# Attention scores of tiles 4 to 15 copied from PSUM to SBUF, three banks in turn, and new instruction lists on every engine

## The chip, the core and the metric

The kernel runs on one core of one Trainium2 chip. The metric is the device time of one execution in microseconds (us), as the median of a few runs. The core has five instruction streams that work side by side and wait for each other by semaphores: TensorE (PE in the profile; PEld is its weight load), VectorE (DVE), ScalarE (ACT), GpSimd (POOL) and SyncE (SP, which here issues nearly all DMAs).

## What is computed

A gated cross-attention block followed by a gated feed-forward block with quantised weights and activations. There are 4 batches of 512 rows, 512 wide.

```python
qp = ctx @ Wq.T + bq ;  kp = ctx @ Wk.T + bk          # ctx: (4, 512, 128)
scores = (qp @ kp.T) * 128**-0.5 * layernorm(x)        # 512 x 512 for each batch
x = x + tanh(g_xattn) * softmax(where(mask, -inf, scores))
# feed-forward: every linear has its weights rounded to -1, 0, 1 (one scale for a matrix)
# and its activations rounded to whole numbers (one scale for a row)
h = layernorm(x)
x = x + tanh(g_ffn) * qlinear(silu(qlinear(h, w_gate)) * qlinear(h, w_up), w_down)
```

The feed-forward is 512 to 2048 and back.

## The kernel before

The 2048 rows are 16 tiles of 128 rows (`t` from 0 to 15, four for each batch). The order of every engine's work is a hand-written list of calls: `up(0, 0)` in the list of TensorE is the first chunk of the up-projection of tile 0. An engine takes its list strictly in order, and each call waits on semaphores for what it needs.

What a tile passes through, with the names in the lists:

- `project_q(b)`, `project_k(b)` (L962, L970): queries and keys of batch `b`, one float32 matmul of 512 columns each, into PSUM; `q_copy`, `k_copy` bring them into `qT` and `kT` in SBUF. They need the batch's context (`load_ctx`).
- `score(t)` on TensorE (L980): one float32 matmul of 512 columns, which the trace shows as two records. `score(t)` on VectorE (L1300) then multiplies the scores, read from PSUM, by the centred x and writes `probs`, of which there are four slots (`NP`). So VectorE's `score(t)` must wait until tile `t - 4` has left its slot.
- `mask_and_max`, `exp`, `residual1`, `stats2`, `centre`, `absmax_x`, `quantise_x`: softmax, first residual, layer norm and rounding to float16 whole numbers. `centre`, `quantise_x` and `residual1` are dealt out over VectorE, ScalarE and GpSimd by strings such as `CENTRE_BY` (V, A, P).
- `transpose_x(t)`: tiles 0 to 3 are transposed by TensorE (L990), later ones by DMA.
- `gate(t, n)`, `up(t, n)`, `down(t, quarter)` (L1012, L1028, L1048): four float16 matmuls of 512 columns each, called a group here. There are 64 groups of each kind, 192 in all. `silu`, `product`, `absmax_hidden`, `inverse_hidden`, `quantise_hidden` and `transpose_hidden` lie between up and down; `residual2` and `store` end a tile.

The weights come in 12 pieces of 1 MiB, `load_w(m, n)` with m = 0 (gate), 1 (up), 2 (down). The scale of a matrix needs all four pieces: `weight_abs` sums absolute values (one gate piece goes by `magnitude` on VectorE and `magnitude_sum` on TensorE), `weight_sum` adds over partitions, `weight_scale` on VectorE makes the inverse scale. Only then can `weight_round(m, n)` and `weight_bound(m, n)` make the ternary piece that `gate(0, n)` or `up(0, n)` waits for.

PSUM has eight banks: two for gate (pG), three for up (pU), two for down (pD), and pA. So `gate` of one chunk waits for the `silu` two chunks before, `up` for the `product` three chunks before, `down` for the `residual2` two tiles before. Where scores go is this:

```python
score_banks = [*pU, pA]
...
bank = score_banks[min(t, TILES - 1)]
if t >= TILES - 1:
    wait_pA(pe, "s", t)
```

Tiles 0 to 2 use the up banks, and all from tile 3 on share pA. `wait_pA` holds `score(t)` on TensorE until VectorE has read the scores of the tile before. So the scores of tiles 8 to 15 stand far down TensorE's list, among the groups.

Of the kernel before, what the change touches and what calls it, by code (L numbers as in the profile page):

```python
# [1786 lines left out]
```

## Time and profile before

| | |
|---|---|
| median of 3 runs | 215.94 us (215.91 to 216.05) |
| profiled execution | span 214.6 us, from the first to the last instruction |
| what lies around the span | 215.94 - 214.6 = 1.3 us |
| TensorE busy | 200.7 us (94%) |
| VectorE busy | 183.7 us (86%) |
| ScalarE busy | 115.9 us |
| GpSimd busy | 100.2 us |

The page gives busy time by engine, a strip of 40 slices of the span, the chain of work that ended last, and groups of instructions by line. A busy share is a mean over the whole span: the strip shows that TensorE is at 6 to 8 tenths in the first seven slices (to 37 us) and at 9 or more in nearly all later ones. Which stage waits, and for what, is read from the timeline of that stage.

### The profile page before, as it was taken

What the parts mean: (1) busy time and instruction counts of PE and PEld (TensorE: products, weight loads), DVE (VectorE), ACT (ScalarE), POOL (GpSimd) and SP (SyncE); (2) the same over time, 40 slices, a digit from 0 to 9 for tenths busy, and PEclk for the clock granted to TensorE, in tenths of its full rate; (3) what the DMA queues carried; (4) which work ended last, traced back from release to release, by engine and by line L of the source; (5) the groups of instructions that cost most, each with busy time, mean ns of one, the idle gap of its engine ahead of it and who ended that gap; (6) DMA issues with size and microseconds to landing.
All of it is one profiled execution on the core that took longest, in us unless ns stands there. A gap on an engine that the chain in (4) does not pass through costs nothing.

```text
span 214.6 us, 2898 instructions
## 1 busy us (share of the span) xinstructions
PE 200.7 (94%) x862; PEld 90.5 (42%) x862; DVE 183.7 (86%) x378; ACT 115.9 (54%) x161; POOL 100.2 (47%) x152
## 2 busy tenths in 40 slices
PE   8766876999999999999999999999999999999993
PEld 7322322444443444444444444444444444444441
DVE  0898979999999999999999989979999899259921
ACT  2169789899599773396062354945243231334320
POOL 2437798934798955779632004427253019100000
PEclk9999579999999999999999999999999999999999
DMA  6999990189907153065236115308751932293692
GB/s 194 423 418 414 403 414 8 24 310 433 389 22 74 28 97 75 0 125 98 56 66 124 28 21 150 98 0 101 224 95 26 229 64 53 42 234 117 124 221 98
DMA packets 47360, 32.84 MB, mean 153 GB/s; under 512 B 40944, under 2 KB 41072, under 8 KB 45808
## 3 DMA queue, kind: packets, MB, share of 16 engines
q1 hardware_dynamic: 47200, 32.51, 53.1%
q10 hardware_dynamic: 144, 0.13, 0.5%
q8 instruction: 7, 0.11, 0.2%
q14 instruction: 9, 0.07, 0.1%
HBM read 18.48 MB, written 4.19 MB: 106 GB/s over the span
## 4 chain that ended last, share of the span: by engine, by line
PE 71%; DMA 11%; ACT 6%; POOL 5%; SPq 3%; issue 2%; DVE 1%; POOLq 0%
PE pD L1048 26%; PE pG L1012 22%; PE pU L1028 19%; DMA stage_b<-in_L_ffn_w_up 10%; PE pA L980 4%; POOL x L544 2%; ACT up_w L730 2%; ACT probs L753 2%; POOL probs L541 1%; DMA xqT<-xq 1%; SPq L388 1%; ACT up_w L736 1%; SPq L383 1%; ACT hid L786 1%; SPq L375 1%
## 5 line engine op out<-in xcount | busy, mean ns | idle before, releaser
L786 ACT ACTIVATE hid<-pG,act_g 128x512 f32<-128x512 f32 x64 | 42.9, 684 | 49.9 <-PE pG L1012 41.6
L1012 PE MATMUL pG<-gate_w,xqT 128*128 128x512 f16 x256 | 62.3, 379 | 2.1 <-ACT kT L749 1.8
L1028 PE MATMUL pU<-up_w,xqT 128*128 128x512 f16 x256 | 61.4, 379 | 0.0
L1048 PE MATMUL pD<-down_w,stage_b 128*128 128x512 f16 x256 | 60.2, 379 | 0.0
L1379 DVE TENSOR_TENSOR hid<-pU,hid 128x512 f32<-128x512 f32 x64 | 42.3, 682 | 8.4 <-ACT hid L786 6.3
L1012 PEld LDWEIGHTS pG<-gate_w,xqT 128*128 128x128 f16 x256 | 24.7, 98 | 33.6 <-issue 4.5
L1028 PEld LDWEIGHTS pU<-up_w,xqT 128*128 128x128 f16 x256 | 24.9, 98 | 31.7 <-issue 1.7
L1048 PEld LDWEIGHTS pD<-down_w,stage_b 128*128 128x128 f16 x256 | 25.0, 98 | 30.6 <-issue 0.6
L608 POOL TENSOR_SCALAR stage_b<-hid,inv 128x1024 f16<-128x1024 f32 x11 | 14.2, 1295 | 19.7 <-DVE inv L1397 19.7
L1388 DVE TENSOR_REDUCE am<-hid 128x1 f32<-128x1025 f32 x16 | 19.4, 1210 | 0.1
L1384 DVE TENSOR_REDUCE hid<-hid 128x1 f32<-128x1024 f32 x16 | 19.2, 1203 | 0.0
L793 ACT ACTIVATE stage_b<-hid,inv 128x1024 f16<-128x1024 f32 x12 | 13.6, 1143 | 9.2 <-DVE inv L1397 9.2
L753 ACT ACTIVATE probs<-probs,negb,rstd 128x512 f32<-128x512 f32 x16 | 12.8, 804 | 8.5 <-POOL negb L525 8.5
L980 PE MATMUL pA<-kT,qT 128*128 128x512 f32 x26 | 14.4, 636 | 0.8 <-DVE probs L1300 0.8
L601 POOL TENSOR_SCALAR out_scale<-den,act_e,down_k 128x1 f32<-128x1 f32 x16 | 5.8, 372 | 19.5 <-DVE den L1394 19.5
L571 POOL TENSOR_TENSOR xs<-den,resd 128x2 f32<-128x2 f32 x8 | 2.2, 279 | 22.3 <-DVE resd L1352 22.1
L1408 DVE SCALAR_TENSOR_TENSOR stage_b<-pD,out_scale,stage_b 128x512 f32<-128x512 f32 x8 | 6.0, 749 | 6.6 <-PE pD L1048 6.3
L1307 DVE CUSTOM_DVE_ANT_0 probs<-probs,mask_u 128x512 f32<-128x512 f32 x16 | 10.6, 689 | 0.0
L1346 DVE TENSOR_REDUCE am<-probs 128x1 f32<-128x512 f32 x16 | 10.5, 672 | 0.0
L541 POOL TENSOR_SCALAR probs<-probs,rsum,tanh_g 128x512 f32<-128x512 f32 x11 | 8.5, 770 | 3.1 <-DVE rsum L1313 3.1
L563 POOL TENSOR_SCALAR xq<-probs,inv 128x512 f16<-128x512 f32 x8 | 7.2, 902 | 3.6 <-DVE inv L1363 3.4
L544 POOL TENSOR_TENSOR x<-probs,x 128x512 f32<-128x512 f32 x6 | 8.2, 1373 | 0.5
(106 smaller groups left out, 243.6 us busy)
## 6 DMA issues: line engine op xcount, KB each, us to landing
stage_a<-in_L_ffn_w_gate SPq DMA_DIRECT2D x4, 1024.0 KB, 11.4
stage_b<-in_L_ffn_w_up SPq DMA_DIRECT2D x4, 1024.0 KB, 17.4
stage_a<-in_L_ffn_w_down SPq DMA_DIRECT2D x4, 1024.0 KB, 11.5
stage_b<-in_x SPq DMA_DIRECT2D x2, 1024.0 KB, 12.0
out<-x SPq DMA_DIRECT2D x8, 256.0 KB, 2.4
out<-stage_b SPq DMA_DIRECT2D x8, 256.0 KB, 2.2
ctx_s<-in_ctx SPq DMA_DIRECT2D x4, 256.0 KB, 10.2
x<-in_x SPq DMA_DIRECT2D x2, 512.0 KB, 5.2
```

What stands on the lines that cost most here:

```text
L544: pool.tensor_tensor(xt(t), probs_t, xt(t), ALU.add).then_inc(x2_pool, 1)
L608: pool.tensor_scalar(out16, part, inv2[:, t:t + 1], 1.0, ALU.mult, ALU.mult).then_inc(hq_pool, 1)
L753: act.activation(probs[:, t % NP, :], probs[:, t % NP, :], ACT.Exp, scale=rstd1[:, t:t + 1], bias=negb[:, t:t + 1], accum_out=sums[:, t:t ...
L786: act.activation(hid[:, t % NH, n * 512:(n + 1) * 512], pG[c % NG][:, :], ACT.Silu, scale=act_g[:, t:t + 1]).then_inc(silu_done, 1)
L793: act.activation(out16, part, ACT.Identity, scale=inv2[:, t:t + 1]).then_inc(hq_act, 1)
L980: pe.matmul(bank[:, :], qT[:, b % NQ, j * P:(j + 1) * P], kT[:, b % NQ, :], start=True, stop=True)\
L1012: ins = pe.matmul(pG[c % NG][:, :], xqT[:, t // TILES % 2, t % TILES, k, :], gate_w[:, n, k, :], start=k == 0, stop=k == KD - 1)
L1028: ins = pe.matmul(pU[c % NU][:, :], xqT[:, t // TILES % 2, t % TILES, k, :], up_w[:, n, k, :], start=k == 0, stop=k == KD - 1)
L1048: ins = pe.matmul(pD[t % ND][:, :], hidT[:, t % 2, k, :], down_w[:, k // KD, k % KD, :], start=k == 0, stop=k == KI - 1)
L1379: dve.tensor_tensor(part, pU[c % NU][:, :], part, ALU.mult).then_inc(prod_done, 1)
L1384: dve.tensor_reduce(hid[:, t % NH, I:I + 1], hid[:, t % NH, 0:1024], AX.X, ALU.max, apply_absolute_value=True).then_inc(am2_part, 1)
L1388: dve.tensor_reduce(am2[:, t:t + 1], hid[:, t % NH, 1024:I + 1], AX.X, ALU.max, apply_absolute_value=True).then_inc(am2_done, 1)
```

## The change

1. The scores of tiles 4 to 15 go into pU[1], pU[2] and pA in turn. A new call `park(t)` copies each one into a place in SBUF that is free at the time: tiles 4 to 7 into the fourth slot of `hid`, 8 to 11 into the context buffers, 12 to 15 into `qT` and `kT` of batches 0 and 1. ScalarE does eleven of the copies, VectorE that of tile 12. VectorE's `score(t)` reads the copy in place of PSUM. `score(t)` on TensorE waits for the copy three tiles back, no longer for VectorE's `score` of the tile before.
2. Every list is ordered anew, the loads too: the first gate piece is now the first load, ahead of x and the context.
3. Work is dealt out anew. `quantise_hidden` on VectorE goes from 9 to 3, on ScalarE from 12 to 13, on GpSimd from 11 to 16; `weight_round` on VectorE from 2 to none, ScalarE 3 to 4, GpSimd 7 to 8; `quantise_x` on VectorE 5 to 1, ScalarE 3 to 5, GpSimd 8 to 10; `centre` on ScalarE 8 to 5, GpSimd 4 to 7.
4. New waits that follow from the places: `silu(3, 0)` for VectorE's `score(7)`, `up` chunks 1 and 2 for the last copies, `weight_sum(1)` for `copy_xT(1)`. `transpose_x(1)` goes through pD[0] in place of pU[0].

```diff
-        score_banks = [*pU, pA]
+        score_banks = [*pU, pA] + [[pU[1], pU[2], pA][t % 3] for t in range(T - TILES)]
+        parked_home = {4: hid[:, 3, 0:S], 5: hid[:, 3, S:2 * S], 6: hid[:, 3, 2 * S:3 * S], 7: hid[:, 3, 3 * S:4 * S],
+                       8: ctx_s[:, 0, :], 9: ctx_s[:, 1, :], 10: ctx_s[:, 2, :], 11: ctx_s[:, 3, :],
+                       12: qT[:, 0, :], 13: kT[:, 0, :], 14: qT[:, 1, :], 15: kT[:, 1, :]}
...
-        CENTRE_BY = 'VPAAVAPAAPVAAVPA'
-        QUANTISE_BY = 'VPPPPPPPAPVAVVAV'
+        PARK_BY = 'AAAAAAAAVAAA'
+        CENTRE_BY = 'PPPAVPAAAVVPPVAP'
+        QUANTISE_BY = 'PPPPPPPAAPPAVAPA'
...
-        SIGN_BY = ['VQQQ', 'QXQX', 'QXVQ']
+        SIGN_BY = ['QQQQ', 'QXQX', 'XXQQ']
...
# SyncE
+            load_w(0, 0)
+            load_x(0)
             load_ctx(0)
-            load_x(0)
+            load_ctx(1)
             load_x(1)
-            load_ctx(1)
             load_masks()
+            load_w(0, 1)
+            load_ctx(2)
             load_w(0, 2)
-            load_w(0, 0)
-            load_w(0, 1)
+            load_x(2)
             load_w(0, 3)
+            load_w(1, 0)
             load_ctx(3)
...
# ScalarE
+            def park(t):
+                wait_parkable(act, t)
+                act.activation(parked_home[t], score_banks[t][:, :], ACT.Identity).then_inc(parked_act, 1)
...
+                    if t == 3:
+                        act.wait_ge(scored, 2 * TILES)
...
# TensorE, score(t)
-                bank = score_banks[min(t, TILES - 1)]
-                if t >= TILES - 1:
-                    wait_pA(pe, "s", t)
+                bank = score_banks[t]
+                if t == TILES - 1:
+                    pe.wait_ge(q_ready[0], 1)
+                elif TILES <= t < TILES + 3:
+                    pe.wait_ge(scored, t - 2)
+                elif t >= TILES + 3:
+                    wait_parked(pe, t - 3)
...
# VectorE, score(t)
-                bank = score_banks[min(t, TILES - 1)]
-                dve.wait_ge(score_done, t + 1)
+                if t < TILES:
+                    dve.wait_ge(score_done, t + 1)
+                    scores = score_banks[t][:, :]
+                else:
+                    wait_parked(dve, t)
+                    scores = parked_home[t]
```

TensorE, from `gate(0, 0)` to the first `up`, before. L1012 is `gate`, L980 `score`, L947 `weight_sum`, L990 `transpose_x`, L1028 `up`.

```order
L1012 MATMUL pG0<-gate_w,xqT 128x512 x4
L980 MATMUL pA<-kT,qT 128x512
L947 MATMUL pD0<-abs_part,ones 128x5
L1012 MATMUL pG1<-gate_w,xqT 128x512 x4
L990 MATMUL pD1<-ident,xq16 128x128 x4
L1012 MATMUL pG0<-gate_w,xqT 128x512 x4
L1012 MATMUL pG1<-gate_w,xqT 128x512 x4
L980 MATMUL pA<-kT,qT 128x512
L990 MATMUL pD1<-ident,xq16 128x128 x4
L1012 MATMUL pG0<-gate_w,xqT 128x512 x4
L1012 MATMUL pG1<-gate_w,xqT 128x512 x4
L1028 MATMUL pU0<-up_w,xqT 128x512 x4
```

The two scores here are those of tiles 6 and 7; those of tiles 8 to 15 all come after the first `up`. The same place after the change, from `score(12)` on (L1049 is `gate`, L1017 `score`, L981 `weight_sum`, L1027 `transpose_x`, L1066 `up`):

```order
L1017 MATMUL pA<-kT,qT 128x512
L1017 MATMUL pU1<-kT,qT 128x512
L1049 MATMUL pG0<-gate_w,xqT 128x512 x4
L1049 MATMUL pG1<-gate_w,xqT 128x512 x4
L981 MATMUL pD0<-abs_part,ones 128x5
L1017 MATMUL pU2<-kT,qT 128x512
L1049 MATMUL pG0<-gate_w,xqT 128x512 x4
L1017 MATMUL pA<-kT,qT 128x512
L1049 MATMUL pG1<-gate_w,xqT 128x512 x4
L1049 MATMUL pG0<-gate_w,xqT 128x512 x4
L1027 MATMUL pD1<-ident,xq16 128x128 x4
L1066 MATMUL pU0<-up_w,xqT 128x512 x4
```

All scores now stand ahead of the first `up`; seven gate groups stand ahead of it where there were six, and one transposition of x where there were two.

GpSimd, from its first `quantise_x` on to the first rounded up piece, before. L563 is `quantise_x`, L541 and L544 `residual1(2)`, L594 `weight_round`, L549 and L552 `std2`, L571 and L575 `gate_scales`.

```order
L563 TENSOR_SCALAR xq16<-probs,inv1 128x512
L541 TENSOR_SCALAR probs<-probs,rsum,tanh_g 128x512
L544 TENSOR_TENSOR x01<-probs,x01 128x512
L594 TENSOR_SCALAR gate_w<-stage_a,winv 128x2048 x2
L549 TENSOR_SCALAR ve2<-mv2 128x2
L552 TENSOR_TENSOR esd2<-ve2,halves 128x2
L571 TENSOR_TENSOR xs<-den1,resd2 128x2
L575 TENSOR_SCALAR act_g<-xs,nws 128x2
L594 TENSOR_SCALAR gate_w<-stage_a,winv 128x2048
L563 TENSOR_SCALAR xq16<-probs,inv1 128x512 x2
L594 TENSOR_SCALAR up_w<-stage_b,winv 128x2048
```

After the change, from the end of `residual1(2)` (L565 is `quantise_x`, L597 `weight_round`, L559 `centre(2)`, L514 to L520 `rstd(2)`):

```order
L565 TENSOR_SCALAR xq16<-probs,inv1 128x512 x2
L597 TENSOR_SCALAR gate_w<-stage_a,winv 128x2048 x2
L573 TENSOR_TENSOR xs<-den1,resd2 128x2
L577 TENSOR_SCALAR act_g<-xs,nws 128x2
L559 TENSOR_SCALAR probs<-x01,mv2 128x512
L597 TENSOR_SCALAR gate_w<-stage_a,winv 128x2048
L551 TENSOR_SCALAR ve2<-mv2 128x2
L554 TENSOR_TENSOR esd2<-ve2,halves 128x2
L597 TENSOR_SCALAR gate_w<-stage_a,winv 128x2048
L514 TENSOR_SCALAR ve1<-mv1 128x4
L517 TENSOR_TENSOR rstd1<-ve1,halves 128x4
L520 TENSOR_SCALAR nrstd1<-rstd1 128x4
```

The next row there is the round of the first up piece, and `quantise_x(2)` and `quantise_x(3)`, which stood ahead of it, follow it. All four gate pieces are rounded on GpSimd, where VectorE did the first.

ScalarE at its start, before (L725 is `tanh_gains`, L749 `k_copy`, L753 `exp`, L730 `weight_abs`, L744 `q_copy`):

```order
L725 ACT_TABLE_LOAD
L725 ACTIVATE tanh_g<-params_s 128x2
L749 ACTIVATE kT<-pG0,params_s 128x512 x2
L753 ACTIVATE probs,sums<-probs,negb,rstd1 128x512 x2
L730 ACTIVATE gate_w,abs_part<-stage_a 128x2048 x3
L744 ACTIVATE qT<-pG1,bqs 128x512
```

And after (L744 is `weight_abs`, L763 `k_copy`, L758 `q_copy`, L767 `exp`, L772 `park`):

```order
L744 ACT_TABLE_LOAD
L744 ACTIVATE gate_w,abs_part<-stage_a 128x2048
L763 ACTIVATE kT<-pG0,params_s 128x512
L758 ACTIVATE qT<-pG1,bqs 128x512
L763 ACTIVATE kT<-pG0,params_s 128x512
L739 ACTIVATE tanh_g<-params_s 128x2
L744 ACTIVATE gate_w,abs_part<-stage_a 128x2048
L767 ACTIVATE probs,sums<-probs,negb,rstd1 128x512 x2
L772 ACTIVATE hid<-pU1 128x512
```

Two weight pieces are now summed ahead of the first two `exp`, and the copies of the scores follow them.

## Rows read from the trace of the kernel before

**Rows 1.** The page, busy us (share of the span) and instructions by engine.

```profile
PE 200.7 (94%) x862; PEld 90.5 (42%) x862; DVE 183.7 (86%) x378; ACT 115.9 (54%) x161; POOL 100.2 (47%) x152
```

**Rows 2.** Windows: stretch, its us, busy us of PE, PEld, DVE, ACT, POOL, clock, DMA.

```profile
21.30:34.70 13.40, 9.50 (x22) 3.25 (x23) 11.38 (x29) 11.12 (x17) 11.56 (x15) 0.75 0.83 336
34.70:46.60 11.90, 11.61 (x55) 5.27 (x56) 11.73 (x31) 11.04 (x13) 7.68 (x10) 1.00 0.34 112
90.00:120.00 30.00, 30.00 (x137) 13.60 (x135) 29.44 (x60) 15.49 (x26) 16.23 (x23) 1.00 0.44 84
```

**Rows 3.** The chain that ended last: start us, us, what.

```profile
118.09 0.86 PE pA L980 x2
...
197.50 13.83 PE pD L1048 x64
211.33 0.03 issue
211.36 0.75 DVE stage_b L1408
```

**Rows 4.** Timeline of PE: start us, us, what, idle before and its releaser.

```profile
34.73 1.02 PE L1012 MATMUL pG<-gate_w,xqT 128*128 128x512 f16 x4 [1.84 <-ACT kT L749]
...
43.11 1.89 PE L1028 MATMUL pU<-up_w,xqT 128*128 128x512 f16 x8
...
49.16 1.02 PE L980 MATMUL pA<-kT,qT 128*128 128x512 f32 x2
...
66.86 1.04 PE L1012 MATMUL pG<-gate_w,xqT 128*128 128x512 f16 x4 [0.17 <-DMA xqT<-xq]
```

**Rows 5.** Timelines of PE and ACT, three waits that a load ended.

```profile
8.03 1.13 PE L962 MATMUL pG<-ctx_s,params_s 128*128 128x512 f32 x2 [1.16 <-DMA ctx_s<-in_ctx]
...
19.23 1.91 ACT L730 ACTIVATE gate_w<-stage_a 128x2048 f16<-128x2048 f32 x1 [0.44 <-DMA stage_a<-in_L_ffn_w_gate]
...
28.27 1.91 ACT L730 ACTIVATE up_w<-stage_b 128x2048 f16<-128x2048 f32 x1 [0.95 <-DMA stage_b<-in_L_ffn_w_up]
```

**Rows 6.** Windows of 1 us, PE alone: stretch, us, PE busy, clock, DMA.

```profile
20.00:21.00 1.00, 0.00 (x0) 1.00 1.01 418
...
22.00:23.00 1.00, 1.00 (x3) 0.57 0.95 360
23.00:24.00 1.00, 1.00 (x2) 0.50 1.04 387
...
29.00:30.00 1.00, 0.53 (x1) 1.00 1.09 451
```

**Rows 7.** Timelines of ACT and DVE: the first exp, the first quantise_x.

```profile
13.30 0.81 ACT L753 ACTIVATE probs<-probs,negb,rstd 128x512 f32<-128x512 f32 x1 [0.85 <-POOL negb L525]
...
25.10 0.49 DVE L1340 TENSOR_SCALAR xq<-probs,inv 128x512 f16<-128x512 f32 x1
```

**Rows 8.** Timeline of POOL: centre(1), the first rounds, the next quantise_x, rstd(2).

```profile
20.82 0.69 POOL L557 TENSOR_SCALAR probs<-x,mv 128x512 f32<-128x512 f32 x1
...
28.56 3.91 POOL L594 TENSOR_SCALAR gate_w<-stage_a,winv 128x2048 f16<-128x2048 f32 x2
...
37.23 1.36 POOL L563 TENSOR_SCALAR xq<-probs,inv 128x512 f16<-128x512 f32 x2 [0.41 <-DVE inv L1363]
...
40.63 0.51 POOL L512 TENSOR_SCALAR ve<-mv 128x4 f32<-128x4 f32 x1
...
42.66 0.21 POOL L518 TENSOR_SCALAR nrstd<-rstd 128x4 f32<-128x4 f32 x1
```

**Rows 9.** Groups by line and shape, ACT, POOL and DVE: busy, mean ns, idle before.

```profile
L744 ACT ACTIVATE qT<-pG,bqs 128x512 f32<-128x512 f32 x3 | 2.0, 675 | 1.3 <-PE pG L962 1.3
...
L608 POOL TENSOR_SCALAR stage_b<-hid,inv 128x1024 f16<-128x1024 f32 x11 | 14.2, 1295 | 19.7 <-DVE inv L1397 19.7
...
L1403 DVE TENSOR_SCALAR stage_b<-hid,inv 128x1024 f16<-128x1024 f32 x9 | 6.7, 759 | 0.1
```

**Rows 10.** Timeline of DVE, two residual1 (both inputs in SBUF).

```profile
17.10 1.13 DVE L1323 SCALAR_TENSOR_TENSOR x<-probs,rgate,x 128x512 f32<-128x512 f32 x1
...
26.72 0.73 DVE L1323 SCALAR_TENSOR_TENSOR x<-probs,rgate,x 128x512 f32<-128x512 f32 x1
```

More of the change, by code:

```diff
@@ L619, in _ @@
             pool.wait_ge(consts, 3)
+            mask(0)
             rstd(0)
-            mask(0)
-            mask(1)
+            rstd(1)
             exp_bias(0)
             valid_sums(0)
+            mask(1)
+            exp_bias(1)
             residual1(1)
-            rstd(1)
+            centre(0)
+            valid_sums(1)
             centre(1)
-            exp_bias(1)
             std2(0)
-            valid_sums(1)
+            residual1(2)
+            quantise_x(0)
             quantise_x(1)
-            residual1(2)
+            weight_round(0, 0)
@@ L657, in _ @@
-            quantise_hidden(0, 0)
-            quantise_hidden(1, 1)
-            centre(6)
-            mask(2)
-            mask(3)
+            weight_round(2, 2)
             std2(3)
-            weight_round(2, 0)
-            quantise_x(6)
-            quantise_x(7)
-            weight_round(2, 3)
             scale_out(0)
             scale_out(1)
+            quantise_hidden(1, 1)
+            up_scales(1)
+            mask(3)
+            quantise_x(6)
+            gate_scales(3)
+            weight_round(2, 3)
@@ L683, in _ @@
             std2(4)
-            std2(5)
+            quantise_hidden(4, 1)
             quantise_x(9)
             gate_scales(4)
+            residual1(10)
+            residual1(11)
+            scale_out(4)
+            scale_out(5)
+            centre(11)
+            up_scales(3)
             up_scales(4)
-            scale_out(4)
+            std2(5)
+            quantise_x(10)
+            quantise_hidden(6, 1)
+            scale_out(6)
             gate_scales(5)
@@ L883, in _ @@
             silu(9, 3)
-            exp(12)
-            exp(13)
-            exp(14)
-            exp(15)
+            quantise_x(11)
             silu(10, 0)
@@ L1617, in _ @@
             stats2(11)
-            stats1(12)
-            centre(10)
-            product(7, 0)
-            quantise_hidden(5, 0)
-            score(12)
-            inverse_std2(4)
-            product(7, 1)
-            product(7, 2)
+            product(7, 3)
+            residual2(3)
+            product(8, 0)
+            product(8, 1)
+            reciprocal_scale(3)
+            reciprocal_scale(4)
+            inverse_std2(5)
+            centre(10)
+            absmax_hidden(6, 1)
+            stats1(12)
@@ L1662, in _ @@
+            inverse_hidden(8)
+            product(10, 3)
             stats2(12)
-            product(10, 0)
-            product(10, 1)
-            product(10, 2)
-            quantise_hidden(7, 0)
-            product(10, 3)
-            inverse_hidden(8)
-            residual1(13)
+            residual1(14)
             stats2(13)
-            residual2(5)
+            centre(13)
             absmax_x(12)
-            centre(13)
-            absmax_hidden(9, 0)
-            product(11, 0)
```

775 lines of the change are left out of this document (393 added, 382 removed).

## The prediction, before the changed kernel was run

> **What bounds the kernel now.** I began with busy time by engine. TensorE is busy for 94% of the span, VectorE for 86% [rows 1], so the first question is where TensorE's 14 us of idle time lie. The windows show it: from 21.3 to 34.7 us TensorE is busy for 9.5 of 13.4 us at a mean clock of 0.75, from 34.7 to 46.6 for 11.6 of 11.9, and from 90 to 120 for the whole 30 us [rows 2]. The timeline agrees. `gate(0, 0)` starts at 34.73 after a wait, and after that the only wait that I find worth a name is 0.17 us ahead of `gate(4, 0)` at 66.86 [rows 4]. The chain of work ends with 64 down matmuls that take 13.83 us without a gap, then one `residual2` from 211.36 [rows 3].
>
> So there are two stages. Until about 43 us the kernel is bound by the chain that prepares the first tiles and the weights. From the first `up` at 43.11 [rows 4] to the last matmul at 211.33 [rows 3] it is bound by TensorE's own work, and what ends later is 214.6 - 211.3 = 3.3 us of residual and store. The sum of the second stage proves it. A group takes 13.83 / 16 = 0.864 us [rows 3]. Six gate groups stand ahead of the first `up`, so 186 of 192 follow it: 160.7 us. Eight scores of 0.86 us [rows 3] (tile 8 is that at 49.16 [rows 4]) are 6.9 us. Together 167.6 of the 168.2 us between 43.11 and 211.33.
>
> From this it follows what the change can be worth. Work that is moved ahead of the first `up` is gained in full, as far as the first `up` doesn't come later and TensorE stays without gaps behind it.
>
> **What leaves the stretch without gaps.** All eight scores of tiles 8 to 15 now stand ahead of the first `up`: -6.9 us. Seven gate groups stand ahead of it in place of six: -0.9. The transposition of tile 3 now stands behind it: four transposes, which I put at +0.2, a quarter of a group for each 128 columns in place of 512. Together -7.6 us.
>
> **When the first `up` starts.** This is the term that I can bound only roughly, and it decides. I follow the chain.
>
> (a) Loads. Three waits give the rate. The context of batch 1, at 8.03 us, ends the first 1.5 MiB; the last gate piece, at 19.23, the first 6; the second up piece, at 28.27, the first 9.5 [rows 5]. That is 0.39 to 0.40 MiB a us, with data flowing from about 4.0 us on. With the first gate piece ahead of everything, the context of batch 0 is complete after 1.75 MiB: 4.0 + 1.75 / 0.395 = 8.4 us.
>
> (b) TensorE then has nothing between its warming matmuls, which end near 4.8, and 8.4 us. In the trace its clock fell to 0.50, which is 1.2 GHz, at about 22.4 us, after it had done nothing from 19.2 to 21.3, and it was back at 1.00 (2.4 GHz) by 29 us, with TensorE busy again in between [rows 6]. The idle stretch now, 3.6 us, is longer than that one of 2.1, so I expect the clock to be low when the first projections start. Three projections at 1.7 instead of 0.86 us cost up to 2.6 us; I take 1.4, as the first score also waits for VectorE's statistics of x. If it stays up, the 1.4 us fall away.
>
> (c) The first `exp` started at 13.30 [rows 7]. Now it needs scores read at 14.0 and 15.7 us and two tiles masked by 17.0, and on ScalarE it stands behind `weight_abs(0, 1)`, whose piece lands at 4.0 + 4.0 / 0.395 = 14.1 and which then takes 1.9. I get 17.5 us, 4.2 later; without the low clock 16.1.
>
> (d) From the first `exp` to the first `quantise_x` it took 25.10 - 13.30 = 11.8 us [rows 7]. I take the same, so `quantise_x(0)` starts at 29.3. The gate scale comes in time for it: the last gate piece lands at 4.0 + 7.25 / 0.395 = 22.4, its sum on ScalarE is done near 26, `weight_scale(0)` near 29.
>
> (e) GpSimd then works without a pause up to the first up piece. In the trace it took 28.56 to 40.63 us, less 0.41 idle, for two rounds, `std2`, `gate_scales`, a third round, two `quantise_x` and a fourth round: 11.7 [rows 8]. Now a fifth round (1.96, half of the pair [rows 8]), `centre(2)` (0.69 [rows 8]) and `rstd(2)` (40.63 to 42.87, 2.2 [rows 8]) stand in that chain: 16.5. So the first up piece is rounded at 45.8. `quantise_x(2)`, moved behind it, adds 0.68 (half of 1.36 [rows 8]), and its transposition 0.3. The first `up` starts at 46.8, 3.7 us later than before. TensorE has time for what stands ahead: seven gate groups and four scores, 9.5 us, from about 33.
>
> Bounds of this term: +2.0, if the clock stays up and the chain (d) is shorter by the second centre that VectorE no longer does; +5.7, if VectorE holds up each of the five rounds by 0.4 us, which is what one `residual1` there lost next to GpSimd (1.13 against 0.73 us [rows 10]).
>
> **The copies.** Eleven copies on ScalarE cost what reading a PSUM bank into SBUF costs there: 0.675 us for `q_copy` [rows 9], 7.4 us in all, spread from 19 to 46 us. They stand between `weight_abs` pieces that arrive one in 2.5 us and take 1.9 to 2.1; so ScalarE falls behind by some of them, and the last of its work that the first `up` depends on, `weight_abs(1, 4)`, must end ahead of `weight_scale(1)`, needed at 43.8 for the fifth round. I get 37 to 39 us: covered by 5 us. If the cover is gone, each further copy costs 0.6 us. VectorE's copy of tile 12 is one read of a bank in place of none, under 0.8 us.
>
> **The reads from SBUF.** VectorE's `score` had one operand in PSUM; now both are in SBUF. A `residual1` on VectorE, which has both inputs in SBUF, took 1.13 us while GpSimd worked, and 0.73 another time [rows 10]. Two of the twelve scores, those of tiles 6 and 7, stand where TensorE soon waits, just ahead of the first products; by this row they cost 0 to 0.8 us together, and I take 0, since TensorE has up to three chunks in its up banks before it needs a product. The Trainium skill states in "SBUF — State Buffer", section "Who interferes with whom", that a VectorE instruction with two SBUF inputs and a GpSimd instruction that reads SBUF exclude each other for the whole instruction. By that rule the two could wait out a whole round each, and the sum would be up to 3.9 us more.
>
> **Behind the first `up`.** VectorE loses six `quantise_hidden` of 0.759 us [rows 9], two rounds and four `quantise_x`, about 9 us of 183.7; it was at 29.4 of 30 us between 90 and 120 [rows 2], so without this relief it could not follow TensorE, which now wants the same products 3% sooner. GpSimd gains five `quantise_hidden` of 1.295 us [rows 9] and some 6 us more; it was at 16.2 of 30 us there [rows 2]. I cost this redealing at nothing; cover is the idle time of GpSimd and ScalarE in that window. `gate(4, 0)` needs `quantise_x(4)` on GpSimd and a DMA transposition; it waited 0.17 us before [rows 4], and as it now stands at nearly the same time after the first `up`, less one score and one group, it may wait 0 to 2 us. `load_x(4)` now stands between transpositions in SyncE's list, and 1 MiB at the rate of (a) is 2.5 us, in front of `transpose_x(5)`, which is wanted eight groups (6.9 us) after `gate(4, 0)`: I take 0, bound 1. The new waits (`silu(3, 0)`, `up` chunks 1 and 2) are for things done some us before; behind `silu(3, 0)` on ScalarE stand the absolute sums of the down weights, so a late `score(7)` would cost there first.
>
> **Sum.** 214.6 - 7.6 + 3.7 = 210.7 span, and 1.3 around it: **212.0 us**.
>
> **Rivals.**
>
> *VectorE and GpSimd hold each other up.* `score(6)` and `score(7)` on VectorE stand ahead of the first products while GpSimd rounds up pieces, 1.96 us each (half of the pair [rows 8]). If one or both wait for a whole round, the products come 2 to 3.9 us late, TensorE waits for their banks, and the time is 213.9 to 215.9; by the 0.4 us of rows 10 it would be 212.4 to 212.8. Against it speaks that two rounds would have to be in the way of two scores that stand three instructions apart. The whole-instruction wait is the rule of the Trainium skill's page "SBUF — State Buffer" quoted above; rows 10 show 0.4 us of it.
>
> *Slower: the clock stays low through the scores.* Ahead of `gate(0, 0)` TensorE has eight projections, twelve scores and four magnitude matmuls, 24 x 0.86 = 20.6 us. At 1.2 GHz they take 41.3, from 8.4 to 49.7; seven groups and four scores later the first `up` is at 59, and the time 224. It decides from a first `up` later than 43.1 + 7.6 = 50.7 us. For it: short waits lie between these matmuls, and the clock stayed low for 6 us when such waits lay between them [rows 6]. Against it: with three banks in turn they wait less than before.
>
> *The change doesn't shorten anything*: freed time of TensorE becomes waits for VectorE, which had 0.6 us to spare in 30 [rows 2]. Then 215.5 to 216.4.
>
> *Better:* the clock doesn't fall and the chain (d) is shorter; first `up` at 43 to 44.8, time 208.2 to 210.
>
> **How the numbers follow.** The forecast (first `up` at 45 to 48.5 us, few waits behind) gets 0.58 and spans 210 to 213.9; the better case 0.12; the two blocking each other 0.12; no change 0.04; slower 0.14. A measurement of this kernel tells 0.2%, 0.4 us, from no change. So faster 0.82, same 0.04, slower 0.14. The range reaches from 208.6, into the better case, to 215.9, the end of the blocking rival, and leaves out the slower case and a little of the better one.
>
> **What would show it.** Right: the first `up` at 45 to 48.5 us; no score behind it; TensorE's windows from there on full; first `exp` near 17.5; a low clock at 8 to 12 us; the last matmul ending 160.6 us after the first `up` starts (168.2 less 7.6), or up to 2 us more. Wrong: gaps of TensorE behind VectorE's products at 48 to 66 us (the blocking rival), a low clock beyond 20 us (the slower one), or ScalarE, with its copies, as what the weight scales wait for.

## The result, and the profile after

The changed kernel takes 223.7 us (median of 4 runs, 222.2 to 225.25), the kernel before beside it 216.0 us (215.91 to 216.05). The ratio is 1.0356, 95% interval 1.0308 to 1.0405. It is slower. I had predicted 212.0 us, with a range of 208.6 to 215.9 and a chance of 0.14 for slower.

The page of the changed kernel answers to [rows 1]: TensorE has nearly the same work in a span of 220.4 us in place of 214.6, and GpSimd has 13.5 us more.

```profile
PE 203.1 (92%) x862; PEld 91.1 (41%) x862; DVE 180.8 (82%) x367; ACT 123.5 (56%) x173; POOL 113.7 (52%) x163
```

TensorE's timeline tells most of it (start us, us, what, and in brackets the idle time before and what ended it). It answers to [rows 4] and to the first row of [rows 5]; L995 is the projection of q, L1003 of k, L1027 `transpose_x`, L1066 `up`, L1049 `gate`, L1085 `down`.

```profile
8.34 2.05 PE L995 MATMUL pA<-ctx_s,params_s 128*128 128x512 f32 x2 [3.58 <-DMA ctx_s<-in_ctx]
10.18 1.92 PE L1003 MATMUL pG<-ctx_s,params_s 128*128 128x512 f32 x2
11.89 1.31 PE L995 MATMUL pG<-ctx_s,params_s 128*128 128x512 f32 x2
...
49.06 0.40 PE L1027 MATMUL pD<-ident,xq 128*128 128x128 f16 x4 [3.03 <-POOL xq L565]
49.65 1.56 PE L1066 MATMUL pU<-up_w,xqT 128*128 128x512 f16 x4 [0.19 <-issue]
51.00 1.91 PE L1049 MATMUL pG<-gate_w,xqT 128*128 128x512 f16 x4
52.70 1.38 PE L1066 MATMUL pU<-up_w,xqT 128*128 128x512 f16 x4
53.92 1.03 PE L1049 MATMUL pG<-gate_w,xqT 128*128 128x512 f16 x4
...
83.54 1.34 PE L1066 MATMUL pU<-up_w,xqT 128*128 128x512 f16 x4 [2.90 <-DMA xqT<-xq]
84.67 1.91 PE L1049 MATMUL pG<-gate_w,xqT 128*128 128x512 f16 x4
86.38 1.61 PE L1085 MATMUL pD<-down_w,stage_b 128*128 128x512 f16 x4
87.82 1.03 PE L1066 MATMUL pU<-up_w,xqT 128*128 128x512 f16 x4
```

Read three things here. The first `up` starts at 49.65, where [rows 4] had 43.11; ahead of it TensorE waits 3.03 us for `quantise_x(2)`. `up(5, 0)` waits 2.90 us at 80.6 to 83.5 for the transposed x of tile 5; before, the longest such wait was 0.17. And behind both waits the groups take longer. From 49.65 to 53.92 three groups go by; at 0.864 us each [rows 3] that is 2.59 us, and it takes 4.27, so 1.7 us are lost. From 83.54 to 87.82 three groups take 4.28: again 1.7.

The windows give the reason (stretch, its us, busy us of PE, PEld, DVE, ACT, POOL, granted clock, DMA): the clock falls behind each of the two waits, to 0.75 and to 0.57 as a mean of 4 us. At 1.00 it is 2.4 GHz, at 0.50 it is 1.2.

```profile
48.00:52.00 4.00, 2.75 (x11) 1.20 (x12) 3.64 (x4) 1.90 (x2) 4.00 (x4) 0.75 0.26 63
52.00:56.00 4.00, 4.00 (x20) 1.76 (x19) 4.00 (x7) 1.97 (x2) 2.24 (x3) 0.82 1.06 424
...
84.00:88.00 4.00, 4.00 (x12) 1.48 (x11) 2.86 (x8) 1.17 (x2) 3.90 (x5) 0.57 0.31 63
```

GpSimd's timeline answers to [rows 8]. L565 is `quantise_x`, L597 `weight_round`, L514 the first instruction of `rstd(2)`, which ends at 46.4. It doesn't pause by more than 0.2 us from 30.26 to the end of the first up piece at 48.33, 18.1 us.

```profile
30.26 1.35 POOL L565 TENSOR_SCALAR xq<-probs,inv 128x512 f16<-128x512 f32 x2
31.59 4.88 POOL L597 TENSOR_SCALAR gate_w<-stage_a,winv 128x2048 f16<-128x2048 f32 x2
...
44.29 0.70 POOL L514 TENSOR_SCALAR ve<-mv 128x4 f32<-128x4 f32 x1
...
46.36 1.97 POOL L597 TENSOR_SCALAR up_w<-stage_b,winv 128x2048 f16<-128x2048 f32 x1
48.31 1.79 POOL L565 TENSOR_SCALAR xq<-probs,inv 128x512 f16<-128x512 f32 x2
50.08 2.40 POOL L597 TENSOR_SCALAR up_w<-stage_b,winv 128x2048 f16<-128x2048 f32 x1
```

The pair of rounds took 3.91 us in [rows 8] and takes 4.88. On VectorE one row stands out, `mask_and_max(6)`, which lies beside the last round above. Other ones of this line take 0.7.

```profile
50.89 2.12 DVE L1352 CUSTOM_DVE_ANT_0 probs<-probs,mask_u 128x512 f32<-128x512 f32 x1
```

The last view explains the 2.90 us: SyncE's queue. `load_x(4)` (1 MiB, L377) is issued at 76.01, after `transpose_hidden(0, 1)` (L406) at 74.73, and 2 us later `transpose_x(5)` (L398).

```profile
74.73 1.23 SPq L406 DMA_TRANSPOSE stage_b<-stage_b  x1
76.01 0.58 SPq L377 DMA_DIRECT2D stage_b<-in_x  x1
...
77.97 1.63 SPq L398 DMA_TRANSPOSE xqT<-xq  x1
```

The group of L398 from 66 to 90 us has the time from issue to landing of its three transpositions. The median is 2.5 us, the longest 5.5: 77.97 + 5.5 = 83.5, the moment at which `up(5, 0)` starts. TensorE wanted it from 80.6 on, 2.6 us after the issue: about its own 2.5, so nothing was left to cover the load.

```profile
DMA to landing us min/median/max: 2.4/2.5/5.5
```

### The profile page after: what moved, and what is told of

It is laid out like the page before. It is cut to its first block, busy times and chain, and to the rows that moved or that the text cites. A ratio compares the mean times of both kernels' runs of the same rounds, so it can differ in the third digit from the quotient of the medians.

```text
span 220.4 us, 2917 instructions
## 1 busy us (share of the span) xinstructions
PE 203.1 (92%) x862; PEld 91.1 (41%) x862; DVE 180.8 (82%) x367; ACT 123.5 (56%) x173; POOL 113.7 (52%) x163
## 4 chain that ended last, share of the span: by engine, by line
PE 57%; POOL 17%; DVE 9%; issue 6%; DMA 5%; ACT 2%; SPq 2%; POOLq 0%; DVEq 0%
PE pD L1085 22%; PE pG L1049 16%; PE pU L1066 15%; POOL gate_w L597 4%; DMA ctx_s<-in_ctx 3%; DMA xqT<-xq 3%; POOL x L546 2%; POOL probs L543 2%; DVE hid L1424 2%; POOL probs L559 1%; POOL xq L565 1%; PE pG L1003 1%; SPq L406 1%; POOL stage_b L611 1%; DVE probs L1352 1%
## 5 line engine op out<-in xcount | busy, mean ns | idle before, releaser
L1066 PE MATMUL pU<-up_w,xqT 128*128 128x512 f16 x256 | 63.8, 384 | 3.4 <-DMA xqT<-xq 2.9
L1049 PE MATMUL pG<-gate_w,xqT 128*128 128x512 f16 x256 | 64.7, 387 | 1.8 <-issue 1.0
L1085 PE MATMUL pD<-down_w,stage_b 128*128 128x512 f16 x256 | 61.2, 382 | 0.0
L1049 PEld LDWEIGHTS pG<-gate_w,xqT 128*128 128x128 f16 x256 | 25.0, 99 | 35.7 <-issue 4.7
L1066 PEld LDWEIGHTS pU<-up_w,xqT 128*128 128x128 f16 x256 | 24.7, 99 | 34.8 <-DMA xqT<-xq 3.4
L1085 PEld LDWEIGHTS pD<-down_w,stage_b 128*128 128x128 f16 x256 | 25.2, 99 | 30.9 <-issue 1.7
L611 POOL TENSOR_SCALAR stage_b<-hid,inv 128x1024 f16<-128x1024 f32 x16 | 20.3, 1270 | 28.2 <-DVE inv L1442 28.1
L813 ACT ACTIVATE stage_b<-hid,inv 128x1024 f16<-128x1024 f32 x13 | 14.7, 1139 | 3.7 <-DVE inv L1442 3.7
L767 ACT ACTIVATE probs<-probs,negb,rstd 128x512 f32<-128x512 f32 x16 | 12.8, 803 | 2.8 <-POOL negb L527 2.7
L1352 DVE CUSTOM_DVE_ANT_0 probs<-probs,mask_u 128x512 f32<-128x512 f32 x16 | 12.2, 780 | 0.1
L565 POOL TENSOR_SCALAR xq<-probs,inv 128x512 f16<-128x512 f32 x10 | 7.7, 776 | 8.0 <-DVE inv L1408 7.9
L1327 DVE BATCH_NORM_STATS2 st<-x 128x6 f32<-128x512 f32 x8 | 5.4, 674 | 7.6 <-DMA x<-in_x 7.6
L1017 PE MATMUL pU<-kT,qT 128*128 128x512 f32 x22 | 11.1, 603 | 0.0
L507 POOL TENSOR_TENSOR mask_u<-masks_u 128x512 int32<-128x512 int32 x4 | 6.1, 1520 | 9.6 <-DMA masks_u<-in_masks 9.6
L597 POOL TENSOR_SCALAR gate_w<-stage_a,winv 128x2048 f16<-128x2048 f32 x4 | 9.0, 2258 | 0.1
```

The source lines that it names most:

```text
L597: pool.tensor_scalar(chunk_of(m, n), stages[m][:, n, :], winv[:, m:m + 1], 1.0, ALU.mult, ALU.mult)\
L611: pool.tensor_scalar(out16, part, inv2[:, t:t + 1], 1.0, ALU.mult, ALU.mult).then_inc(hq_pool, 1)
L813: act.activation(out16, part, ACT.Identity, scale=inv2[:, t:t + 1]).then_inc(hq_act, 1)
L1049: ins = pe.matmul(pG[c % NG][:, :], xqT[:, t // TILES % 2, t % TILES, k, :], gate_w[:, n, k, :], start=k == 0, stop=k == KD - 1)
L1066: ins = pe.matmul(pU[c % NU][:, :], xqT[:, t // TILES % 2, t % TILES, k, :], up_w[:, n, k, :], start=k == 0, stop=k == KD - 1)
L1085: ins = pe.matmul(pD[t % ND][:, :], hidT[:, t % 2, k, :], down_w[:, k // KD, k % KD, :], start=k == 0, stop=k == KI - 1)
```

## The experiments

Two theories. **Theory 1:** three prices with places of their own: a late first `up`, the wait behind `load_x(4)`, and half clock after each of the two waits. **Theory 2:** VectorE and GpSimd hold each other up all along, by instructions that both read SBUF, and the rest follows from that. If so, mending one place moves the loss to another. All gains below are against the changed kernel's 1.0356 or 223.7 us; each ratio is against runs of the kernel before on the same chip (215.8 to 216.1 us). The interval of the 1.0356 is 2.1 us wide, so a gain is known to about 1 us.

**e1: `load_x(4)` earlier.**

```diff
 # SyncE
+            load_x(4)
             transpose_x(4)
             transpose_hidden(0, 1)
-            load_x(4)
```

> Undone: load_x(4) stands ahead of transpose_x(4) again, nothing else. Theory 1 (three separate prices after the change: a late first up, 2.9 us of waiting for the transposed x of tile 5 behind load_x(4), and 1.7 us of half clock after each of two waits): the wait of 2.9 us at 80.6 us and the half clock after it go, so 4 to 4.6 us less than the changed kernel, span near 216. Theory 2 (the lateness comes from GpSimd and VectorE holding each other up all along; the load is only where it shows): the wait moves elsewhere, less than 1.5 us gained.

Measured: 220.14 us (220.02 to 220.8), ratio 1.0196 [1.0177, 1.0214], 3.5 less. The same group of transpositions:

```profile
DMA to landing us min/median/max: 2.4/2.5/2.6
```

The wait of 2.90 is gone, and so is the low clock behind it. That stretch of the windows now reads:

```profile
84.00:88.00 4.00, 4.00 (x21) 1.81 (x19) 3.93 (x10) 3.34 (x5) 3.90 (x5) 1.00 0.39 75
```

The first `up`, at 50.02, is not earlier. Nor is `transpose_x(5)` issued earlier (77.75 in place of 77.97): it lands sooner because no load is in front of it. So the place of one load cost 2.9 us of waiting and about 1.7 of clock. Of these 4.6 it gives back 3.5, less than the 4 to 4.6 of theory 1 and more than the 1.5 of theory 2, as waits of 0.6 for another transposition and 0.8 for VectorE come up later. Between the two profiled runs, each the fastest of its kernel, the span falls by 2.2 us, from 220.4 to 218.2.

**e2: the context of batch 0 first.** `load_w(0, 0)` comes behind the masks again, and ScalarE takes the sums of the first two gate pieces when they are there.

```diff
 # SyncE
-            load_w(0, 0)
-            load_x(0)
             load_ctx(0)
+            load_x(0)
...
             load_masks()
+            load_w(0, 0)
 # ScalarE
-            weight_abs(0, 0)
             k_copy(0)
...
-            weight_abs(0, 1)
             exp(0)
             exp(1)
+            weight_abs(0, 0)
...
             k_copy(2)
+            weight_abs(0, 1)
```

> Undone: the first gate piece is loaded behind x, context and masks, and ScalarE does the first two exp ahead of the first two weight sums. Theory 1: first exp near 13.5 us in place of 17.6, first quantise_x 3 to 4 us sooner, GpSimd's rounds start when the gate scale is there, near 29, so the first up near 47 in place of 49.65: 2.5 to 3 us less in all, with the wait behind load_x(4) unchanged. Theory 2: the start is not what is short; less than 1 us.

Measured: 221.71 us (220.53 to 222.72), ratio 1.026 [1.0213, 1.0307], 2.0 less. The first `up`, at 49.01, is only 0.6 us earlier, though the first `exp` starts 3.3 us sooner (14.29). A new wait shows why: with two sums in front, ScalarE's `q_copy` comes late to TensorE's scores.

```profile
22.48 1.10 PE L1017 MATMUL pU<-kT,qT 128*128 128x512 f32 x2 [2.84 <-ACT qT L758]
```

Behind it the magnitude matmuls take 5.29 us in place of 3.60, the sum of the gate weights on TensorE comes at 29.40 and the gate scale at 30.8. GpSimd waits 1.08 us for the scale, and its first round starts at 30.89, 0.7 sooner than in the changed kernel. The loads matter, then, but the start chain has several ends close together. My edit of ScalarE's list was too early for `weight_abs(0, 1)`; e6 has it later.

**e3: no idle TensorE ahead of the two late starts.** Nineteen warming matmuls in place of eight, and ten small ones into a free bank ahead of `transpose_x(2)`. These add work that the output doesn't need.

```diff
-WARM = 8
+WARM = 19
...
 # TensorE, keep(n)
-                    pe.matmul(pU[1][:, 0:P], ones[:, :], ones[:, :], start=True, stop=True)
+                    pe.matmul(pU[0][:, 0:P], ones[:, :], ones[:, :], start=True, stop=True)
...
+            keep(10)
             transpose_x(2)
```

> Added: eleven more warming matmuls at the start and ten small matmuls on TensorE just ahead of transpose_x(2), both into banks that nobody reads then; nothing else. Theory 1: the first projections take 0.86 in place of 1.7 us, so the first exp comes 1.4 us sooner, at 16.2, and the first up about as much; and the half clock behind the wait at 46 to 49 us, worth 1.7 us, is gone: together 2 to 3 us less. Rival: the low clock is hidden behind other waits: less than 0.7 us.

Measured: 220.37 us (219.48 to 221.39), ratio 1.0201 [1.0165, 1.0238], 3.3 less. With the longer warming the first projections take 0.93 and 0.86 us in place of 1.84 and 1.71, the first `exp` starts at 16.27 and the first `up` 1.9 us sooner. The wait ahead of `transpose_x(2)` is 0.80, and the clock is full behind it:

```profile
47.16 0.40 PE L1027 MATMUL pD<-ident,xq 128*128 128x128 f16 x4 [0.80 <-POOL xq L565]
47.75 1.02 PE L1066 MATMUL pU<-up_w,xqT 128*128 128x512 f16 x4 [0.20 <-issue]
...
52.45 1.90 PE L1066 MATMUL pU<-up_w,xqT 128*128 128x512 f16 x8 [0.86 <-DVE up_w L1496]
54.95 1.24 PE L1066 MATMUL pU<-up_w,xqT 128*128 128x512 f16 x5 [0.60 <-DVE hid L1425]
```

The last two rows are what the late start and the low clock had covered. `weight_bound(1, 1)` on VectorE stands behind the `mask_and_max(6)` of 2.12 us, and as TensorE is now quicker, it waits 0.86 us for it, and 0.60 for a product. That is the blocking of my first rival, at its place, at 1.5 us.

**e4: the first gate round on VectorE**, to take 2 us out of GpSimd's chain.

```diff
-        SIGN_BY = ['QQQQ', 'QXQX', 'XXQQ']
+        SIGN_BY = ['VQQQ', 'QXQX', 'XXQQ']
 # GpSimd
-            weight_round(0, 0)
 # VectorE
             weight_scale(0)
+            weight_round(0, 0)
```

> Undone: the first gate piece is rounded by VectorE again, which takes 1.3 us there, right behind the gate scale. Theory 1 (GpSimd's chain of five rounds sets the first up): the chain is shorter by one round of 2.0 to 2.4 us, first up near 47.5, 2 us less in all. Rival (VectorE's chain sets it): no gain, or up to 1.3 us more.

Measured: 224.26 us (222.89 to 224.58), ratio 1.0368 [1.0326, 1.041]: nothing gained. GpSimd's chain is a round shorter, but three instructions of VectorE that take 0.7 us elsewhere now take 1.9 to 2.3 (L1351 `mask_and_max(4)`, L1344 `score(5)`, L1494 `weight_bound(0, 3)`):

```profile
36.85 2.10 DVE L1351 CUSTOM_DVE_ANT_0 probs<-probs,mask_u 128x512 f32<-128x512 f32 x1
...
42.60 1.86 DVE L1344 SCALAR_TENSOR_TENSOR probs<-x,mv,hid 128x512 f32<-128x512 f32 x1
...
46.07 2.34 DVE L1494 TENSOR_SCALAR gate_w<-gate_w 128x2048 f16<-128x2048 f16 x1
```

Each ends 0.54 or 0.55 us behind a round on GpSimd, whose timeline has the ends of these at 36.44 + 1.97 = 38.41, 41.55 + 2.37 = 43.92 and 45.89 + 1.97 = 47.86. So each ended only after the round beside it, wherever in the round it had started.

```profile
36.44 1.97 POOL L597 TENSOR_SCALAR gate_w<-stage_a,winv 128x2048 f16<-128x2048 f32 x1
40.47 0.19 POOL L551 TENSOR_SCALAR ve<-mv 128x2 f32<-128x2 f32 x1 [2.06 <-DVE mv L1374]
...
41.55 2.37 POOL L597 TENSOR_SCALAR gate_w<-stage_a,winv 128x2048 f16<-128x2048 f32 x1
...
45.89 1.97 POOL L597 TENSOR_SCALAR up_w<-stage_b,winv 128x2048 f16<-128x2048 f32 x1
```

Here theory 2 holds: GpSimd then waits 2.06 us for VectorE, TensorE waits 2.98 for the `weight_bound(0, 3)` of 2.34 us, and the first `up` is at 51.04, 1.4 later. What was taken off one engine came back through the other.

**p1 and p2: the blocking by itself.** Three additional instructions of the form of `score` on VectorE, into a place nobody reads, between `copy_xT(0)` and `copy_xT(1)` while GpSimd rounds. In p1 both inputs are in SBUF, in p2 one is in PSUM. Nothing is left out.

```diff
 # VectorE, copy_xT(t)
+                if t == 1:
+                    for k in range(3):
+                        dve.scalar_tensor_tensor(hid[:, 2, k * 512:(k + 1) * 512], xt(6), mv1[:, 0, 0:1], xt(7), ALU.subtract, ALU.mult)
```

In p2 `pD[0][:, :]` stands in place of `xt(7)`.

> Added: three instructions of the form of VectorE's score, just ahead of copy_xT(1), with both inputs in SBUF, while GpSimd rounds weight pieces; results that nobody reads. If the two engines exclude each other for a whole instruction: at least one of the three takes 1.2 to 2.6 us or a round of GpSimd grows by 0.5 us for each that goes ahead of it. If they only slow down for part of it: 0.7 to 1.1 each, rounds under 2.4.

> The same three instructions with one input in PSUM, as VectorE's score had before. If only the second input in SBUF makes them wait: 0.74 us each, and the round of GpSimd beside them takes 1.96. If VectorE and GpSimd disturb each other anyway: as in the run with both inputs in SBUF.

Measured, one run each: 228.88 us for p1, 225.58 for p2. The three instructions, in p1:

```profile
32.95 4.35 DVE L1419 SCALAR_TENSOR_TENSOR hid<-x,mv 128x512 f32<-128x512 f32 x3
```

and in p2:

```profile
32.81 2.03 DVE L1419 SCALAR_TENSOR_TENSOR hid<-x,mv,pD 128x512 f32<-128x512 f32 x3
```

The same instruction, at the same place, with the same operation: one input moved from PSUM to SBUF costs 2.3 us, more than a round's 1.97. Most of it lies in one of the three, which takes 2.46 us; in p2 none takes more than 0.74. In p1 (duration ns min/median/max):

```profile
L1419 DVE SCALAR_TENSOR_TENSOR hid<-x,mv x3: 741/1308/2455, 33.0 to 36.6; 128x512 f32<-128x512 f32 x3
```

This agrees with what the Trainium skill states in "SBUF — State Buffer", section "Who interferes with whom", that a VectorE instruction with two SBUF inputs and a GpSimd instruction that reads SBUF exclude each other for the whole of it. So it is no matter of 0.4 us, as I had taken from [rows 10].

**e5: e1 and e3 together.**

> The early load_x(4) and the matmuls that keep the clock up, together. If the prices are separate, their gains of 3.5 and 3.3 us add up: 223.7 - 6.8 = 216.9 us. If both undo the same lateness, 219 to 220.

Measured: 217.98 us (217.51 to 218.82), ratio 1.0106 [1.0079, 1.0133]. It gives 5.7 of the 6.8 us that the two give apart; 2.2 us of waits for transposed x take the place of the 2.9. The granted clock is 1.00 over the whole span.

**e6: e1, e2 with `weight_abs(0, 1)` behind `exp(3)`, and the ten small matmuls** (warming matmuls at eight again).

> The first gate piece loaded behind x, context and masks; ScalarE does exp of tiles 0 to 3 ahead of the second weight sum; load_x(4) early; ten small matmuls ahead of transpose_x(2). Separate prices: the first round on GpSimd near 28.5 in place of 31.6, the first up near 46.7, and no wait behind load_x(4): 214 to 215.5 us, which is under the kernel before. If VectorE and GpSimd eat the earlier start by waiting for each other: 216 to 218.

Measured: 216.88 us (216.41 to 218.21, 7 runs), ratio 1.006 [1.0037, 1.0082]. With the context first, GpSimd's rounds start at 28.58 in place of 31.59, and the first `up` follows by the same 3 us, to 46.67, as theory 1 had it (46.7). The time does not: it lies in the 216 to 218 that I had given to VectorE and GpSimd waiting for each other. Behind the first `up` TensorE waits 0.86 us for `up_w`, twice for a product (0.9) and 1.0 for transposed hidden values. The pair of rounds itself is no shorter (4.89).

**e7: `rstd(2)` later on GpSimd**, the only edit.

```diff
 # GpSimd
             weight_round(0, 3)
-            rstd(2)
             weight_round(1, 0)
...
             gate_scales(1)
+            rstd(2)
             exp_bias(2)
```

> The changed kernel with one edit on GpSimd alone: rstd(2), three small instructions that lay from 44.29 to 46.36 us between weight_round(0, 3) and weight_round(1, 0), comes behind gate_scales(1), ahead of an exp_bias(2) for which GpSimd waited 1.84 us. Theory 1 (the late start costs by its own length and then once more through the clock): weight_round(1, 0) starts 2.1 us sooner, transpose_x(2) waits some 1.0 us in place of 3.03, the first up piece starts near 47.6 in place of 49.65, the clock falls less behind it, so the time is 2.1 to 3.8 us shorter: near 220.4 (219.5 to 221.6); the wait of 2.9 near 81 and its low clock stay. Theory 2 (VectorE and GpSimd hold each other up all along): taking 2.1 us of small instructions out of the row brings the large ones together, VectorE waits them out instead, and less than 1 us is gained: 222.7 or more.

Measured: 221.13 us (220.34 to 222.38, 6 runs), ratio 1.0244 [1.0218, 1.027], 2.6 less, as theory 1 had it (219.5 to 221.6). But of the 2.1 us only 1.06 reach the first `up`, at 48.59; the round and the two `quantise_x` behind the gap took 1.97 and 1.79 and now take half a microsecond more each. In this trace `weight_bound(0, 3)` lies beside that round (44.23 to 44.92), and a `mask_and_max` runs until 47.21 beside the first `quantise_x`.

```profile
44.17 2.50 POOL L597 TENSOR_SCALAR up_w<-stage_b,winv 128x2048 f16<-128x2048 f32 x1
46.66 2.32 POOL L565 TENSOR_SCALAR xq<-probs,inv 128x512 f16<-128x512 f32 x2
```

The other half is theory 2's. Part of the gain in this profile is chance: the wait for x of tile 5 is still there, 2.8 us until 82.34, and the clock did not fall behind it (1.00 from 80 to 88 us).

**e8: e6 and e7 together**, with four small matmuls in place of ten.

> Three fixes (load_x(4) ahead of transpose_x(4), context of batch 0 first, small matmuls ahead of transpose_x(2)) with the fourth, rstd(2) behind gate_scales(1), and four small matmuls in place of ten. With the three the first up piece was at 46.67 and the time 216.9 us. Theory 1: weight_round(1, 0) starts near 41.3, quantise_x(2) ends near 44.1, the first up piece is near 44.7, all behind it comes 1.9 to 2.1 us sooner: 214.9 (214.3 to 215.8), below the kernel before at 215.8. Theory 2: VectorE then waits out the rounds in other places, the waits of 0.86 and 0.60 behind the first up pieces grow by about what was won, and the time stays at 216.2 or more.

Measured: 215.08 us (214.51 to 216.59, 12 runs), the kernel before 216.09 beside it; ratio 0.9967 [0.9947, 0.9987]. With three edits of order and four small matmuls, the change is faster than the kernel before by 0.3% (0.1 to 0.5). The waits of TensorE from 40 us on (line, what for, us in all, times, longest):

```profile
PE pD L1027 <- POOL xq L565: 1.1, 1, 1.1
PE pG L1049 <- DMA xqT<-xq: 0.9, 1, 0.9
PE pU L1066 <- DVE hid L1425: 0.9, 2, 0.6
PE pU L1066 <- DVE up_w L1496: 0.8, 1, 0.8
```

**e9: e8 with `weight_bound(1, 1)` ahead of `mask_and_max(6)` on VectorE**, against the wait of 0.8 for `up_w`.

```diff
 # VectorE
             copy_xT(2)
+            weight_bound(1, 1)
             mask_and_max(6)
             score(7)
-            weight_bound(1, 1)
```

> The four fixes and one edit on VectorE: weight_bound(1, 1) comes behind copy_xT(2), ahead of mask_and_max(6), which took 2.12 us beside the round of up chunk 2 on GpSimd while a product waited 0.86 us for the bound. Theory 1: that wait goes if the bound is done before the round starts, 0.5 to 0.9 us less than the four fixes: 214.2 (213.6 to 215.0). Theory 2: whatever stands there on VectorE waits out the round, the bound itself then takes some 2 us, and the time is that of the four fixes within 0.3 us or longer.

Measured: 214.89 us (214.4 to 216.2, 11 runs), ratio 0.9963 [0.9944, 0.9982]: no difference from e8 that these runs can tell. Theory 2 had it right: whatever stands there waits out the round.

```profile
47.01 2.13 DVE L1496 TENSOR_SCALAR up_w<-up_w 128x2048 f16<-128x2048 f16 x1
```

## Why the prediction was wrong

The span came out at 220.4 in place of 210.7. The 9.7 us are: 2.85 for the first `up`, 2.9 for the wait behind `load_x(4)`, 3.4 for twice 1.7 of half clock, 0.3 for a wait for a product, and 0.3 that I cannot place. Around the span lay 1.8 us in place of 1.3, and it is 1.8 in every later run of the kernel before as well: the 1.3 probably paired a median with the span of another execution. And the median is 1.5 above the profiled run.

- **What leaves the stretch without gaps, -7.6: right.** From the first `up` to the last matmul at 217.20 it took 167.55 us, and less the waits and the clock (2.9 + 3.4 + 0.3) that is 160.95. I had 160.6.
- **(a), (b), (c): right.** The context landed at 8.34 (8.4). The first projections ran at half speed: q to k 1.84 us, k to q 1.71, in place of 0.86. The first `exp` started at 17.61 (17.5):

```profile
17.61 0.81 ACT L767 ACTIVATE probs<-probs,negb,rstd 128x512 f32<-128x512 f32 x1
```

- **(d): mis-sized by 0.85.** From there to `quantise_x(0)` it took 12.65 us, not 11.8; it started at 30.26, not 29.3. I took the stretch over from the kernel before, where GpSimd's `residual1(2)` stood behind the first `quantise_x`; in the new list it stands ahead. The inverse that `quantise_x(0)` needs was there at 29.48, and GpSimd was in `residual1(2)` until 30.15: 0.7 of the 0.85.
- **(e): mis-sized, the larger part of the late first `up`.** I had 16.5 us for GpSimd's chain, at the durations of [rows 8]; it took 18.1, of which 0.97 in the first pair of rounds. Behind it stood 1.34 us to the first `up` in place of 0.98. In all 49.65 in place of 46.8, 6.5 us later than before, where I took 3.7 and had 5.7 as the upper bound. What VectorE does to the rounds I had put at nothing in the sum, and at 0.4 us for each in the bound. Two of VectorE's instructions lie beside the first two: `score(4)`, which now reads its scores from SBUF, and `weight_bound(0, 0)`. The first round takes 2.40 us; before, with a `score` beside it that read PSUM, it took 1.96. The second takes 2.50, and in p2, where `weight_bound(0, 0)` came only at its end, 1.97. So by these rows `score(4)` took 0.44 and `weight_bound(0, 0)` 0.53. The first two rows are VectorE's, the next two the rounds, all after the change; the last is the second round in p2:

```profile
31.08 1.07 DVE L1345 SCALAR_TENSOR_TENSOR probs<-x,mv,hid 128x512 f32<-128x512 f32 x1 [0.58 <-POOL xq L565]
34.02 0.70 DVE L1495 TENSOR_SCALAR gate_w<-gate_w 128x2048 f16<-128x2048 f16 x1 [0.34 <-POOL gate_w L597]
...
31.59 2.40 POOL L597 TENSOR_SCALAR gate_w<-stage_a,winv 128x2048 f16<-128x2048 f32 x1
33.97 2.50 POOL L597 TENSOR_SCALAR gate_w<-stage_a,winv 128x2048 f16<-128x2048 f32 x1
...
33.56 1.97 POOL L597 TENSOR_SCALAR gate_w<-stage_a,winv 128x2048 f16<-128x2048 f32 x1
```

- **`load_x(4)`, "I take 0, bound 1": wrong.** It was 2.9. I costed the load at its own 2.5 us and let 6.9 us of matmuls cover it. But the load waited in SyncE's list behind `transpose_hidden(0, 1)`, whose input comes late, and `transpose_x(5)` was issued 2 us behind it. What I left out was the time at which SyncE comes to it: by then the transposition had 2.6 us to its use and took 2.5 without a load in front, so nothing covered the load. e1 shows it.
- **Half clock after a wait: left out.** I priced it at the start of the kernel, step (b), and not behind waits later on. The late first `up` makes TensorE wait 3.03 us, as TensorE had its gates done at 46.0, and this costs 1.7 us more. The wait behind `load_x(4)` costs 1.7 again; in e2 and e7 the same wait cost no clock, so this part is not sure to come. e3 and e1 take each away.
- **The copies: covered, as I had it,** though the last sum of the up weights on ScalarE ends at 40.1 us and not at 37 to 39: it is 6 us ahead of the round that needs the scale. **The redealing** costs nothing that I can find, but it freed less: VectorE's busy time fell by 2.9 us and not by 9. Its sixteen `score` grew from 11.8 to 13.5 us and its `mask_and_max` from 11.0 to 12.5. TensorE's only waits behind 56 us are those named above.
- **The rivals.** The blocking of `score(6)` and `score(7)` came, but through `mask_and_max(6)`; it cost 0.3 us here, since TensorE was late itself, and 1.4 to 1.5 in e3, e6 and e8. The slower rival had the wrong place: the scores were not slow (the clock was 1.00 from 12 to 44 us). I gave the clock one place to fall at, and it fell at two others. That is why slower stood at 0.14.

Both theories hold in part. Theory 1 has the larger part of the time: with e1, e3's small matmuls and e2 in one kernel 6.8 of the 7.7 us of loss against the kernel before are gone, where the separate prices would have brought 8.2 to 9.7. Theory 2 has the rest and decides what an edit in the start chain brings: 0 of 2 us in e4, half in e7, nothing in e9. From e8's 215.1 it is still 3.1 us to the 212.0 of the prediction. Its first `up`, at 45.53, is 1.3 us sooner than I had it; against that stand waits of 2.6 behind it (0.9 + 0.9 + 0.8 in the rows of e8), 0.5 around the span, 0.5 of the median over the profiled run, and 0.8 that I cannot place.

Open: the timed runs of the changed kernel scatter by 3 us, where the kernel before scatters by 0.1 to 0.8 us in the same comparisons. The run with the longest span, 223.3, has the lowest mean clock, 0.960, and the profiled one, the shortest, 0.985, so part of it may be how often the clock falls. But the two runs between them have nearly one span (221.7 and 222.0) at clocks of 0.974 and 0.984. And e8 scatters by 2.1 us at a clock of 0.997 to 1.00, which I could not explain.

## What to carry to other kernels

Where an earlier start makes room, look at each queue for the item that is placed by order alone: ask when its issuer comes to it and what stands behind it, not only how long it takes. A long wait of TensorE can cost more than itself (1.7 us here behind 2.9 and 3.0, though not in every run), so price the stretch behind it at half clock as well. Moving an operand from PSUM to SBUF frees the bank and ties VectorE to GpSimd; beside long GpSimd instructions count up to a whole one of them on VectorE (2.46 us in p1 in place of 0.74), and half a microsecond on each GpSimd instruction that is held (2.40 and 2.50 in place of 1.97).

## What the runs showed of the hardware

- The clock's fall after a wait is not sure. The wait at `up(5, 0)` was 2.8 to 2.9 us in the changed kernel, e2, e3 and e7, and the clock behind it was 0.57 (84 to 88) in the first, 0.62 (80 to 84) in e3, and 1.00 (80 to 88) in e2 and e7. The Trainium skill states in "TensorE: Matmul & The Clock Gate", section "What's actually happening", that the same kernel can have different numbers of slow matmuls from run to run; the spread of the mean clock from 0.960 to 0.985 in the changed kernel's runs agrees.
- The granted clock as recorded is not all of it. Behind a wait of 3.58 us the changed kernel's projections take twice 0.86 us; in e3, where the wait was 0.26, they take 0.93 and 0.86. Yet the window from 8 to 12 us of the changed kernel shows 1.00:

```profile
8.00:12.00 4.00, 3.66 (x5) 1.62 (x6) 2.78 (x9) 0.20 (x2) 0.35 (x1) 1.00 1.06 417
```

- An instruction of VectorE with one SBUF input can be held as well: `weight_bound` (f16 in SBUF to f16 in SBUF) took 2.34 us in e4 and 2.13 in e9 beside a round, 0.68 otherwise. Of the instructions seen beside rounds, `bn_stats` (0.68) and the sums of `weight_abs` (1.19) were not held.
